# Shared expert fed from the router's transposed rows, results scattered to their tokens, queues divided anew

## The diff under test

The shared units take their rows from x3t, the transposed rows that the router's matmul reads, now 256 tokens wide; they have no load and no mT. Shared units of half 0 are placed beside those rows; of half 1, units 0 and 1 run before the scan ends. Expert 12 of half 0 goes behind the scan, so 20 units stand there and 18 before. The slot lists carry a third number, 4 x token + choice, and each result of a routed unit is written by an indirect DMA to that row; the shared result goes to row 4 x token + 3. The combine loads 128 x 4 rows of a block in one plain DMA. GpSimd's queue issues the result stores and the expert weight loads of units beside the scan; SyncE's the combine's loads. The scan's B rows are asked for apart from its C rows. In the combine the final multiply-add (fin) is put one step later, and buffers are divided anew. The diff, cut:

```diff
-        todo = [("mT", first, 0), ("mT", first, 1)]
+        todo = [("mT", first, a) for a in range(2) if out[first].routed]
...
-    run([(0, 15, k, 0) for k in range(2)], 64 + 21, [1])
-    run([(0, 15, k, 0) for k in range(2, 4)], 128 + 20, [1])
-    run([(0, e, 0, 0) for e in range(2)], 128 + 43, [1])
-    run([(0, e, 0, 0) for e in range(2, 13)], 192 + 14, [2, 2, 3])
-    s = run([(0, 13, 0, 0), (0, 14, 0, 1)], LAST + 9, [1])
-    s = run([(1, 15, k, 0) for k in range(2)], s, [1])
-    s = run([(1, 15, k, 0) for k in range(2, 4)], s, [1])
-    run([(1, e, 0, (2, 1, 3, 0)[e % 4]) for e in range(NE)], s, [1])
+        for t in todo:
+            step = next(slots)
+            out[t[1]].at[(t[0],) + t[2:]] = step
+            pieces.append((step, t))
+        return step + 1
+    def each(start, *counts):
+        n = 0
+        while True:
+            step = start + n
+            for _ in range(counts[n % len(counts)] if step < LAST + 9 else 1):
+                yield step
+            n = n + 1 if not LAST - 1 <= step < LAST + 8 else LAST + 9 - start
+    for q in range(2):
+        run([(0, 15, 2 * q, 0)], each(64 * q + 77, 1))
+        run([(0, 15, 2 * q + 1, 0)], each(64 * q + 85, 1))
+    run([(0, e, 0, 0) for e in range(2)], each(128 + 37, 1))
+    run([(1, 15, 0, 0)], each(192 + 13, 2))
+    run([(1, 15, 1, 0)], each(192 + 17, 2))
+    s = run([(0, e, 0, 0) for e in range(2, 12)], each(192 + 21, 2, 2, 3))
+    s = run([(0, 12, 0, 1)], each(max(s, LAST + 9), 1))
+    s = run([(1, 15, 2, 2)], each(s, 1))
+    s = run([(1, 15, 3, 2), (0, 13, 0, 0), (0, 14, 0, 1)], each(s, 1))
+    run([(1, e, 0, (0, 2, 1, 3)[e % 4]) for e in range(NE)], each(s, 1))
...
-    late = [u for u in UNITS if u.half == 1 and not u.routed and u.part == 2][0].at[("w1", 0)]
     for b in range(8):
-        out[(0, b)] = late + 3 * b
-        out[(1, b)] = END1 + 6 + b
+        out[(0, b)] = UNITS[E0].at[("w1", 0)] + 3 * b
+        out[(1, b)] = END1 + 5 + b
...
+    for i, u in enumerate(UNITS):
+        for rw in range(2):
+            p.put(p.pool, u.at[("w2", 1, rw)] + 1, "y", i, rw)
+    for i, u in enumerate(UNITS):
+        if loads(i) and early(i):
+            k = before(i)
+            for m in range(2):
+                for piece in range(2):
+                    at = 64 + 9 if k < 0 else UNITS[k].at[("w1", 2 * piece + 1) if m == 0 else ("w2", piece, 1)] + 1
+                    p.put(p.pool, at, "load", i, m, piece)
...
-        p.put(p.pool, s - 4 if h == 0 else s - 3, "cgather", h, b)
         p.put(p.pe, s, "comb", h, b)
         p.put(p.dve, s + 1, "st4", h, b)
         p.put(p.act, s + 1, "norm4", h, b)
-        p.put(p.dve, s + 2, "fin", h, b)
+        p.put(p.dve, s + 3, "fin", h, b)
...
-            return wa[:].rearrange("p m n -> p (m n)")[:, 2048 * b:2048 * (b + 1)].bitcast(F32)
-        def cg(h, b, k):
+            return (w_zr, w_ab)[b // 4][:, 2048 * (b % 4):2048 * (b % 4 + 1)].bitcast(F32)
...
-                room = (av, bv)[b % 2].rearrange("p a n t -> p (a n t)")[:, 0:4096].bitcast(BF16)
-            else:
-                room = (w_xr, w_wr, w_late[:, 0, :], w_late[:, 1, :])[b // 2][:, (b % 2) * 4096:(b % 2 + 1) * 4096]
-            return room[:, k * D:(k + 1) * D]
+                return (av, bv)[b % 2].rearrange("p a n t -> p (a n t)")[:, 0:4096].bitcast(BF16)
+            return (wa[:, 0, :], wa[:, 1, :], w_xr, w_wr)[b // 2][:, (b % 2) * 4096:(b % 2 + 1) * 4096]
...
-            def load_shared(i, a):
-                x = UNITS[i]
-                if i >= 1:
-                    sy.wait_ge(p_t, od.t[("mT", i - 1, a)] + 1)
-                sy.wait_ge(v_x2, u_read(i))
-                for slot in range(2):
-                    sy.wait_ge(d_x3s[slot], X3_VAL[last_of(od.xl, slot, 2 * x.half + x.part // 2)])
-                row = 256 * x.part + 128 * a
-                sy.dma_start(xg(a), scr_x3[x.half][row:row + 128, :]).then_inc(d_xs[a], 16)
-            def store_y(i, rw):
-                x = UNITS[i]
-                sy.wait_ge(a_cev, 4 * i + 2 + rw + 1)
-                sy.dma_start(scr_y[x.half][x.row(rw):x.row(rw) + 128, :], ysc[:, rw, :]).then_inc(d_ys[rw], 16)
...
-            def load_cy(h, b):
-                wait_cg(sy, h, b)
-                sy.dma_start(cg(h, b, 0), scr_y[h][SHARED + 128 * b:SHARED + 128 * b + 128, :]).then_inc(d_xc[b], 16)
+            def load_cg(h, b):
+                if h == 0:
+                    if b < 2:
+                        sy.wait_ge(p_y, LAST)
+                    else:
+                        sy.wait_ge(p_cb, b - 1)
+                done = 1 + max(i for i, u in enumerate(UNITS) if u.half == h)
+                for rw in range(2):
+                    sy.wait_ge(d_ys[rw], 16 * done)
+                if h == 1:
+                    sy.wait_ge(p_c, 4 * done)
+                sy.dma_start(cg(h, b), scr_y[h].rearrange("(t k) n -> t (k n)", k=4)[128 * b:128 * (b + 1), :]
+                             ).then_inc(d_xc[b], 16)
...
-                if q_ >= 1 and q_ < NQ and r_ < 4:
-                    load_rep(q_, r_)
+                if step < LAST - 4 and r_ >= 60:
+                    load_b(q_ + 1, r_ - 60)
+                if step < LAST - 4 and r_ >= 61:
+                    load_c(q_ + 1, r_ - 61)
+                if 1 <= q_ < NQ and r_ == 0:
+                    load_c(q_, 3)
...
-            def cgather(h, b):
-                wait_cg(g, h, b)
-                for k in range(3):
-                    g.indirect_dma_start(cg(h, b, 1 + k), None, scr_y[h],
-                                         bass.IndirectOffsetOnAxis(sli[:, h, k, b:b + 1], 0),
-                                         bounds_check=bound, oob_is_err=False).then_inc(d_cg[b], 16)
-            bound = g.to_reg(SHARED + L // 2 - 1)
+            def load_e(i, m, piece):
+                x, k = UNITS[i], before(i)
+                if k >= 0:
+                    if m == 0:
+                        g.wait_ge(p_w1, 4 * k + 2 + 2 * piece)
+                    else:
+                        g.wait_ge(p_c, 4 * k + 2 + 2 * piece)
+                if x.routed:
+                    g.wait_ge(d_ce[1], 16 * 30)
+                else:
+                    g.wait_ge(d_ce[0], 32)
+                g.dma_start(wbuf(x.buf, m, piece), scr_e[x.expert, m, piece]).then_inc(e_done(i, m, piece), 16)
+            def store_y(i, rw):
+                x = UNITS[i]
+                g.wait_ge(a_cev, 4 * i + 2 + rw + 1)
+                if x.routed:
+                    g.indirect_dma_start(scr_y[x.half], bass.IndirectOffsetOnAxis(sinfo[:, x.half, 2 * x.expert + rw, 2:3], 0),
+                                         ysc[:, rw, :], None, bounds_check=bound, oob_is_err=False
+                                         ).then_inc(d_ys[rw], 16)
+                else:
+                    row = 256 * x.part + 128 * rw
+                    g.dma_start(scr_y[x.half].rearrange("(t k) n -> t k n", k=4)[row:row + 128, 3, :],
+                                ysc[:, rw, :]).then_inc(d_ys[rw], 16)
+            bound = g.to_reg(4 * (L // 2) - 1)
...
-                if 4 * q + tb >= 1:
-                    pq, ptb = (q, tb - 1) if tb else (q - 1, 3)
+                n = 2 * q + tb // 2
+                if n >= 1:
+                    pq, ptb = (q, 1) if tb >= 2 else (q - 1, 3)
                     s.wait_ge(p_t, od.t[("logit", pq, ptb)] + 1)
-                s.copy(x3t[:], fbk(task)[:].bitcast(BF16).rearrange("p (k n) -> p k n", k=8)).then_inc(a_fev, 1)
+                    s.wait_ge(p_w1, 4 * shared(n - 1) + 4)
+                s.copy(x3t[:, :, (tb % 2) * 128:(tb % 2 + 1) * 128],
+                       fbk(task)[:].bitcast(BF16).rearrange("p (k n) -> p k n", k=8)).then_inc(a_fev, 1)
...
-                if c == 0:
+                    t.wait_ge(e_done(i, 0, c // 2), 16 * LOAD_IX[i])
+                if c == 0 and x.routed:
                     t.wait_ge(a_tev, od.t[("mT", i, 1)] + 1)
+                elif c == 0:
+                    n = 4 * x.half + x.part
+                    t.wait_ge(a_fev, od.f[("x3T", n // 2, 2 * (n % 2) + 1)] + 1)
+                rows = xgT if x.routed else x3t
...
+    where[:, 1] = 4 * token[:, None, :] + np.arange(3, dtype=np.int32)[None, :, None]
```

More of the change, by code:

```diff
@@ L38 @@
 for _name, _n in (("conv_b", NG), ("dt_w", NG), ("dt_b", NG), ("a_log", NG * NS), ("d", NG), ("io_e", NE), ("io_s", NE),
-                  ("over", 3 * HB), ("tok", HB), ("cst", 4)):
+                  ("over", 3 * HB), ("cst", 4)):
     KC[_name] = (NCW, _n)
     NCW += _n
-NFW = 728 + 2 * NRT
+NFW = 728 + 3 * NRT + 6 * HB
 class Plan:
@@ L63, in __init__, with run @@
         self.at = {}
[L65 to L68, removed]
 def make_units():
     out, pieces = [], []
-    def run(members, start, pattern):
+    def run(members, slots):
         first = len(out)
@@ L78, in run @@
             out.append(Unit(half, expert, part, buf, n > 0))
-        todo = [("mT", first, 0), ("mT", first, 1)]
```

(153 more changed lines are left out.)

46 lines of the change are left out of this document (15 added, 31 removed).

## What the kernel has to compute

```python
xz = ln(x) @ in_proj_w                      # 1024 -> 4096, split in x_ and z
x_ = silu(causal_conv4(x_) + conv_b)
B, C, dt = split(x_ @ x_proj_w)             # 16, 16, 1
dt = softplus(dt * dt_w + dt_b)
h_t = exp(dt * A) * h_(t-1) + dt * x_ * B   # 2048 channels x 16 states, over 2048 tokens
y = (sum_n(h * C) + x_ * D) * silu(z)
x = x + ln(y @ out_proj_w)                  # 2048 -> 1024

u = ln(x)
p = softmax(u @ router_W); top 3 of 15
shared = relu(u @ sW1 + sb1) @ sW2 + sb2    # 1024 -> 1024 -> 1024
routed = sum over the 3 of p_e * (relu(u @ eW1[e] + eb1[e]) @ eW2[e] + eb2[e])
x = x + ln(shared + routed)
```

## Where the time went without the edit

| | |
|---|---|
| time, median of 3 runs (lowest to highest) | 2752.79 us (2748.64 to 2757.37) |
| profiled execution, its own time | 2747.73 us |
| its span on the slowest core (4) | 2746.1 us |
| spans of the 8 cores | 2695.7 to 2746.1 us |
| busy: TensorE, VectorE, ScalarE, GpSimd | 1579.5, 1909.7, 1600.6, 241.2 us |
| mean granted TensorE clock, core 4 | 0.792 |
| mean DMA rate | 145 GB/s |

### Profiler output for the unedited kernel

How to read it: one execution, slowest core, us unless ns; L and a number is a source line. 1 busy time by engine, 2 the same in 40 slices (tenths; PEclk the granted TensorE clock), 3 DMA queues, 4 the chain that set the end, 5 groups by cost and what they waited for, 6 DMA issues and landing times.

```text
span 2746.1 us, 29556 instructions; the slowest of 8 cores (2695.7 to 2746.1 us)
## 1 busy us (share of the span) xinstructions
PE 1579.5 (58%) x7761; PEld 775.5 (28%) x7864; DVE 1909.7 (70%) x1494; ACT 1600.6 (58%) x2937; POOL 241.2 (9%) x206
## 2 busy tenths in 40 slices
PE   2634344435445654464366676577776656688973
PEld 1201111111122311122132332244443234356640
DVE  1197999987589999886899999789999520200003
ACT  4535666553687775557776765777676332344432
POOL 0000000000000000000170000011110022201121
PEclk9857577767777877777588787799998877999996
DMA  8299455667483544843113234355555495899943
GB/s 183 82 160 154 81 105 93 107 106 163 130 205 78 129 104 99 155 118 116 37 25 102 74 97 155 100 178 163 171 195 176 167 232 117 270 292 315 290 165 124
DMA packets 94129, 399.15 MB, mean 145 GB/s; under 512 B 21652, under 2 KB 30452, under 8 KB 68232
## 3 DMA queue, kind: packets, MB, share of 16 engines
q1 hardware_dynamic: 79720, 289.06, 33.2%
q0 software_dynamic: 14240, 108.13, 22.6%
HBM read 424.55 MB, written 123.58 MB: 200 GB/s over the span
## 4 chain that ended last, share of the span: by engine, by line
issue 42%; PE 20%; DVE 14%; DMA 11%; ACT 9%; another core or an unknown queue 1%; DVEq 1%; ACTq 0%; SPq 0%; POOLq 0%
PE ps_y L1508 6%; DVE abv L1049 5%; DMA xt<-x 4%; PE ps_f L1423 4%; DVE hv L1038 4%; PE ps_a L1534 3%; PE ps_f L1460 2%; ACT abv L1318 2%; PE ps_c L1551 2%; DMA bcrep<-scr_bc 2%; DMA wr<-scr_out 2%; DMA scr_x<-xt 1%; PE ps_f L1437 1%; DVE h_last L1047 1%
## 5 line engine op out<-in xcount | busy, mean ns | idle before, releaser
L1038 DVE TENSOR_TENSOR_SCAN hv<-abv 128x2056 f16<-128x2056 f16 x256 | 1136.5, 4440 | 64.7 <-ACT abv L1318 46.5
L1318 ACT ACTIVATE abv<-ds,kc 128x512 f16<-128x512 f16 x1024 | 654.3, 710 | 72.7 <-DVE hv L1038 54.7
L1508 PE MATMUL ps_y<-abv,km 128*128 128x512 f16 x1024 | 358.8, 486 | 504.6 <-DVE abv L1049 504.4
L1028 DVE TENSOR_TENSOR abv<-ds,bcrep 128x2048 f16<-128x2048 f16 x256 | 309.2, 1208 | 64.1 <-PE ps_y L1508 30.9
L1049 DVE TENSOR_TENSOR abv<-hv,bcrep 128x2048 f16<-128x2048 f16 x256 | 312.0, 1219 | 0.0
L1508 PEld LDWEIGHTS ps_y<-abv,km 128*128 128x128 f16 x1024 | 104.5, 112 | 685.1 <-issue 640.9
L1423 PE MATMUL ps_f<-xlnT,wr 128*128 128x512 bf16 x856 | 254.1, 450 | 73.2 <-ACT zr L1210 35.2
L935 DVE BATCH_NORM_STATS2 bst<-ps_f 128x6 f32<-128x512 f32 x11 | 7.7, 697 | 386.3 <-issue 261.2
L1534 PE MATMUL ps_a<-xgu,wa 128*128 128x256 bf16 x1600 | 199.8, 285 | 16.6 <-ACT xgu L1275 10.8
L1284 ACT ACTIVATE hT<-ps_a,b 128x256 bf16<-128x256 f32 x304 | 126.7, 468 | 140.6 <-PE ps_a L1534 135.2
L1551 PE MATMUL ps_c<-wa,hT 128*128 128x512 bf16 x776 | 196.3, 404 | 18.3 <-ACT hT L1284 14.2
(11 more groups left out here) (191 smaller groups left out, 1807.0 us busy)
## 6 DMA issues: line engine op xcount, KB each, us to landing
wa<-scr_e SPq DMA_DIRECT2D x76, 1024.0 KB, 6.5
scr_e<-e_w POOLq DMA_DIRECT2D x30, 2048.0 KB, 17.8
wr<-scr_in SPq DMA_DIRECT2D x24, 1024.0 KB, 9.4
bcrep<-scr_e SPq DMA_DIRECT2D x20, 1024.0 KB
scr_y<-ysc SPq DMA_DIRECT2D x76, 256.0 KB
xt<-x SPq DMA_DIRECT2D x32, 512.0 KB, 6.6
bcrep<-scr_bc SPq DMA_DIRECT2D x32, 512.0 KB, 15.4
wr<-scr_out SPq DMA_DIRECT2D x14, 1024.0 KB, 17.1
```

The source lines that it names most:

```text
L1028: v.tensor_mul(bv[:, step % 2, :, 2:T + 2], wdt[:, s_ % 2, :].unsqueeze(1).broadcast_to((128, 4, T)), brep[:, 4 * j:4 * j + 4, :]).then_in ...
L1038: v.tensor_tensor_scan(hv[:].rearrange("p n t -> p (n t)"), av[:, step % 2].rearrange("p n t -> p (n t)"), bv[:, step % 2].rearrange("p n ...
L1318: inst = s.activation(av[:, step % 2, n, 2:T + 2], dtv[:, s_ % 2, :], ACT.Exp, scale=k_a[:, g, 4 * j + n:4 * j + n + 1])
L1508: inst = t.matmul(YB[:], k_eyh, bv[:, step % 2, n, 2:T + 2], start=False, stop=(j == 3 and n == 3))
```

## On the chip

Change in run time: -1.4%.

The changed kernel took 2717.44 us (median of 4 runs, 2715.57 to 2760.37), the kernel before 2755.08 us beside it (4 runs). The ratio is 0.9862, with a 95% interval of 0.9832 to 0.9892: faster by 1.4%, some 38 us, where 2679 us was forecast. The profiled execution took 2716.03 us; its slowest core, again core 4, has a span of 2714.3 us, against 2746.1.

A forecast was written before the change was run, and what follows sets the result against it. VectorE was taken to bound the kernel to about 2157 us, then expert units on TensorE, then an unhidden combine. Terms 10 + 16 + 2 + 10 + 36 = 74 us off 2752.8 gave 2679 us, range 2640 to 2730.

The forecast's parts named there:

- Scan: Stretch up to about 2157 us, bounded by VectorE: 10 us less, from shorter waits for B and C rows.
- B rows: Beside the scan, VectorE waited 18.0 us at quarter turns; asking for B without C's wait between saves 10 us.
- Behind the scan: Expert units one after another on TensorE: savings of 16 us, 2 us and 10 us.
- one unit fewer: Behind the scan, where two units start 15.74 us apart, one unit less stands: 16 us saved.
- two shared units without transposes: Behind the scan, the two shared units remaining there lose their transposes: 2 us saved.
- idle stretch: Near 2258 us, 18.09 us idle during shared-row fetch; expert 12 and a shared unit fill part: 10 us saved.
- Tail: Combine after the last unit, 88 us: plain loads replace 24 gathers, later fin overlaps blocks; about 52 us, 36 less.
- The way to the slower side: GpSimd's in-order queue: waiting stores delay gathers, 5 us in each of 20 units, 100 us, about 2779; slower chance 0.06.

## Looking back

### Why the prediction was wrong

The kernel became faster by 1.4% because its last combine is 37 us shorter on the slowest core and the stretch of expert units before it 24 us; it did not become faster by the forecast 2.7% because the scan ends 28 us later there, mainly since ScalarE's next layernorm waits for transposes that the change delays. The direction was right, the time 38 us too low.

- **Scan, forecast 10 us less, measured 28 us more: this is the step that failed.** The forecast took one term, the B rows, and put what the moved row transposes do to ScalarE's list at nothing, without a reason. The change delays two transposes in quarters 1 and 2 by four steps, and ScalarE's next layernorm waits for the buffer they read: four waits, 25.2 us in all, none before, with VectorE's scan stopped for 13.6 and 4.9 us behind the first two. That lengthens the scan by 16 us in each of two places (scans 80 to 88 and 144 to 160 on core 4). With those transposes delayed alone, in the kernel before, it took 1.06% more time. With the layernorm started two steps later in the changed kernel, its ratio to the kernel before went from 0.986 to 0.977, and core by core the last scan started 3 us earlier than before instead of 33 later (median of cores 4 to 7). That is the main cause of the missing half. Both steps were to be read from the kernel's plan: x3T stands one step behind w1's last piece, norm1 at step 16, and xl has two slots.
- **B rows, 10 us forecast, 3.4 measured.** VectorE's waits for B and C rows fell from 18.0 to 14.6 us on core 4, in the median of all cores from 13.6 to 12.1. The wait of 8.7 us at the second turn is gone. The one of 9.3 us at the first turn is gone too, but 8.2 and 6.4 us stand some steps behind it.
- **First weights, not in the forecast.** GpSimd's queue now asks for 4 MB just as the residual rows of the first quarter are stored; the next load of those rows is issued 27.3 us after the store (707.82 to 735.12 us), 19.4 us before the change. This and the moved row waits make scans 64 to 80 19 us longer on core 4. With those 4 MB asked for later, by SyncE's queue, VectorE's longest wait for the residual add fell by 9 us there and the stretch by 6 us (median of cores 4 to 7), by 11 with the layernorm moved too; the kernel's ratio did not move beyond its interval (0.985 against 0.986).
- **What the scan gained elsewhere.** The last quarter is 12.6 us shorter from scan 192 to 216 on core 4. The forecast has no term for it, and no run takes it apart.
- **Behind the scan: one unit fewer, 16 us, two shared units without transposes, 2 us, and 10 us of an idle stretch filled: 28 forecast, 23.5 measured.** The idle stretch was misread. It was put down to the fetch of shared rows; that fetch is gone and the stretch is not. TensorE was busy 19.18 of the 50 us from 2234 us before, and is busy 9.15 of the 37 us from 2290 us after, so 31 us idle became 28. In both, GpSimd issues the 24 indirect DMAs of the router's slots, and in both ScalarE stands still beside them (18.3 us before, 15.5 us after). The windows, before and after:

```profile
2234.00:2284.00 50.00, 19.18 (x159) 12.02 (x158) 5.62 (x30) 9.35 (x17) 23.06 (x24) 0.69 0.92 154
```

```profile
2187.00:2290.00 103.00, 86.95 (x639) 55.64 (x648) 28.70 (x92) 48.91 (x98) 16.51 (x18) 0.95 0.80 268
2290.00:2327.00 37.00, 9.15 (x31) 3.43 (x33) 0.00 (x0) 3.36 (x6) 19.56 (x21) 0.63 0.43 93
```

(Columns: stretch, its length, busy us and count of TensorE, its weight loads, VectorE, ScalarE, GpSimd; granted clock, DMA share, GB/s.)

- **Tail, 36 us forecast, 36.6 measured.** 88.4 us became 51.8. That the total came out is in part luck: the forecast was eight blocks at 4 us and 20 us around them, measured were blocks of 3.1 us, some 25 us in all, and 27 us around them. With the three expert rows of each token gathered by indirect DMA again, the tail was 56 to 79 us by core; with the final multiply-add one step earlier again, 66 to 67 us, blocks 5.56 us apart instead of 3.2. On cores 0 to 3 of the kernel before the tail was only 69 to 71 us: they lack VectorE's stop of 10.4 to 19.2 us. So some 19 us of the gain are on every core, and the rest only on the die that set the time.
- **The way to the slower side, that a store in GpSimd's queue holds up what is behind it and costs 5 us in each unit,** came true once, in reverse: a result store stood behind the 24 slot writes and the read of the lists, and ScalarE waited for it:

```profile
2311.82 0.96 POOL L885 DMA_INDIRECT scr_si<-info,sli  x1 [0.30 <-issue]
2314.48 1.67 POOL L888 DMA_DIRECT2D sinfo<-scr_si  x1 [1.70 <-issue]
2323.32 0.59 POOL L915 DMA_DIRECT2D scr_y<-ysc  x1 [7.16 <-DMA sinfo<-scr_si]
```

  ScalarE's next eviction came at 2326.18 us, after 11.85 us of waiting. It did not come in each of the 20 units: the last two start 15.74 us apart, as before.

### What to carry to other kernels

When a task is moved later, look for whoever writes the buffer it reads, and move that one too: here a delay of four steps for a transpose, harmless in itself, stopped an in-order engine and with it the scan that bounds the kernel. Sum such a change over every engine's list, not only over the transfers it takes away. At the end of a kernel, where nothing hides it, a chain that hands each block to another engine and back is worth one step of distance: 5.56 us a block became 3.2. And hold a core against the same core, several of them: one core alone can stand 11 us off before an edit has acted at all.

### What the runs showed of the hardware

VectorE and ScalarE stood still beside a row of indirect DMAs that GpSimd issues 1.3 us apart, and the trace shows no input that VectorE still lacked. With gathers in the tail VectorE stopped for 10.4 to 19.2 us on cores 4 to 7 of the kernel before, and for 16.1 to 22.5 us on cores 5 to 7 of the run that put them back; in the changed kernel, without them, on none. The trace puts the release to "remote", on one core to nothing, and what it was stays open: no run takes it apart.

An indirect store issued by GpSimd beside the scan took 1.74 us (median of 22, up to 5.02), behind it 1.02 us (38, at most 1.03). The Trainium skill, page "SBUF — State Buffer", section "SBUF: two separate sides", says that while VectorE runs an operation that takes both ports, GpSimd is locked out and cannot write the descriptors of its DMAs. The two medians agree with that, though no run here separates the lock from other causes. The Trainium skill, page "DMA: Bandwidth & Descriptors", section "SWDGE vs HWDGE vs iDMA", gives plain transfers to SyncE's or ScalarE's queue; moving the first plain weight load to SyncE's queue, and later, shortened a wait by 9 us without a difference in the kernel's time that is clear of its interval.
